# Order of VectorE and ScalarE work in an exact recurrence, its last step and the start of the feed-forward part

**Profile.** How to read it: one execution, slowest core, us unless ns; L and a number is a source line. 1 busy time by engine, 2 the same in 40 slices (tenths; PEclk the granted TensorE clock), 3 DMA queues, 4 the chain that set the end, 5 groups by cost and what they waited for, 6 DMA issues and landing times. The chain is left out here.

```text
span 481.2 us, 4559 instructions; the slowest of 8 cores (477.4 to 481.2 us)
## 1 busy us (share of the span) xinstructions
PE 317.8 (66%) x1417; PEld 231.0 (48%) x1417; DVE 428.5 (89%) x661; ACT 385.3 (80%) x765; POOL 76.7 (16%) x47
## 2 busy tenths in 40 slices
PE   2937775775853856956947956948838913689904
PEld 2836664665642643643633643744624701455404
DVE  8998798899998997599999899999979776699995
ACT  6677588598799597898997898998797987766930
POOL 0152130140113160140140140140110110000000
PEclk9986795885986597987986987976977976679965
DMA  7300000000000000000000000000000000000000
GB/s 200 137 1 1 0 1 0 0 2 1 1 0 0 0 2 1 0 0 1 1 0 0 2 0 1 1 1 0 1 1 1 1 0 0 22 0 1 0 0 22
DMA packets 2041, 4.86 MB, mean 10 GB/s; under 512 B 480, under 2 KB 1120, under 8 KB 1888
## 3 DMA queue, kind: packets, MB, share of 16 engines
q1 hardware_dynamic: 2016, 4.56, 3.3%
HBM read 4.30 MB, written 0.26 MB: 9 GB/s over the span
## 5 line engine op out<-in xcount | busy, mean ns | idle before, releaser
L552 ACT ACTIVATE x_links<-x_links 128x383 f32<-128x383 f32 x168 | 85.9, 542 | 0.0
L341 POOL TENSOR_SCALAR x_links<-x_links 128x1016 f32<-128x1016 f32 x22 | 37.5, 1704 | 292.8 <-DVE x_links L765 194.2
L775 DVE TENSOR_REDUCE h_sums<-h_links 128x8 f32<-128x3064 f32 x22 | 72.5, 3338 | 0.9 <-ACT h_links L539 0.9
L431 PE MATMUL side<-hs_all,wT 128*128 128x512 f32 x96 | 53.7, 680 | 28.3 <-ACT gate L585 26.6
L385 PE MATMUL x_prod<-x_diag,st_hh 128*128 128x256 f32 x88 | 40.0, 454 | 22.9 <-ACT x_grid_part L519 22.8
L765 DVE TENSOR_TENSOR_SCAN x_links<-keep,x_grid_part 128x1024 f32<-128x1024 f32 x22 | 50.3, 2286 | 0.2 <-ACT x_grid_part L519 0.2
L765 DVE TENSOR_TENSOR_SCAN h_links<-keep,h_grid_part 128x1024 f32<-128x1024 f32 x22 | 49.0, 2272 | 0.2
L526 ACT COPY x_links<-x_prod 128x512 f32<-128x512 f32 x44 | 37.6, 863 | 11.8 <-PE x_prod L385 11.0
L532 ACT ACTIVATE x_links<-x_links 128x512 int8<-128x512 uint8 x22 | 42.7, 1942 | 0.7
L371 PE MATMUL x_prod<-ones,bias_in 128*128 128x512 f32 x44 | 26.2, 594 | 23.2 <-DVE st_all L746 8.7
L585 ACT ACTIVATE gate<-side,scale 128x512 f32<-128x512 f32 x48 | 33.1, 707 | 10.0 <-PE side L431 9.7
(11 more groups left out here) (191 smaller groups left out, 934.0 us busy)
## 6 DMA issues: line engine op xcount, KB each, us to landing
hs_all<-in_xT_all SPq DMA_DIRECT2D x1, 2048.0 KB, 12.2
gate<-in_w_ffn SPq DMA_DIRECT2D x1, 576.0 KB, 13.2
gate<-in_x_rep SPq DMA_DIRECT2D x1, 352.0 KB, 3.5
gate<-in_wx_rep SPq DMA_DIRECT2D x1, 256.0 KB, 4.3
gate<-in_wh_rep SPq DMA_DIRECT2D x1, 256.0 KB, 5.1
xT_own<-in_xT_own SPq DMA_DIRECT2D x1, 256.0 KB, 13.4
x_own<-in_x_own SPq DMA_DIRECT2D x1, 256.0 KB, 2.7
out<-x_own SPq DMA_DIRECT2D x2, 128.0 KB, 1.7
```

Of the source, the lines that this page charges most:

```text
L341: nc.gpsimd.tensor_scalar(minus_slots(c)[:, rows, 0:P - 1], prefix_slots(c)[:, rows, 0:P - 1], -1.0, 1.0, ALU.mult, ALU.mult).then_inc(neg ...
L431: nc.tensor.matmul(side[n % SIDE_BANKS][:, :], wT[:, j, m, :], token_chunk(c), start=True, stop=True).then_inc(y_ready, 1)
L552: nc.scalar.activation(row, row, ACT.Copy, accum_out=sums[X][:, n:n + 1]).then_inc(x_rows_summed, 1)
L775: return v.tensor_reduce(sums[H][:, rows], links[H][:, rows, 0:CHAIN - 1], AX.X, ALU.add)
```

**Timings so far.**

| what | value |
| --- | --- |
| median of 3 executions | 484.81 us (484.31 to 485.09) |
| profiled execution | 482.99 us; span of its slowest core 481.2 us |
| VectorE (DVE) busy | 428.5 us, 89% |
| ScalarE (ACT) busy | 385.3 us, 80% |
| TensorE (PE) busy | 317.8 us, 66% |
| one row of x folded on ACT (L552, and the read of its sum) | 542 ns + 221 ns, 0.50 us from one row to the next |
| eight rows folded on DVE (L775) | 3338 ns |
| magnitudes of one third of gate on DVE (L1239, L1240) | 1.15 us + 2.29 us |
| clip and rounding of the own gate on DVE (L1282, L1283) | 1.03 us + 0.97 us |
| sig of the own rows on ACT (L1187) | starts at 456.75 us, 1.57 us |
| the second block starts | 412.9 us |

**Task.**

```python
xw = jnp.einsum('ntd,dh->nth', x, Wx) + b
def step(prev_h, xw_t):
    next_h = jnp.tanh(xw_t + prev_h @ Wh)
    return (next_h, next_h)
_, hs = jax.lax.scan(step, h0, jnp.swapaxes(xw, 0, 1))
...
def act_qdq(x):                       # 16 bits, one scale for the whole tensor
    qmax = 2.0 ** (ACT_BITS - 1) - 1.0
    scale = jnp.maximum(jnp.max(jnp.abs(x)) / qmax, 1e-12)
    return jnp.clip(jnp.round(x / scale), -qmax - 1.0, qmax) * scale
...
x = act_qdq(x)
up = act_qdq(x @ lpbq_dequant(w_up).T)
gate = act_qdq(x @ lpbq_dequant(w_gate).T)
sig = fixed_qdq_u16(jax.nn.sigmoid(gate))
gate = act_qdq(gate * sig)
o = act_qdq(gate * up)
return o @ lpbq_dequant(w_down).T
```

**Patch.**

- In steps 1 to 10 both halves of x's prefix are scanned ahead of h's spread; before, the second half came behind it. In step 0 the weight parts of h come ahead of x's scans.
- In steps 1, 3, 4, 9 and 10 the last 2, 3, 2, 3 and 2 rows of x are folded in one VectorE instruction and no longer on ScalarE. In step 0 ScalarE folds the late rows of x earlier.
- The second byte pass of a step stands behind the step's last side slots.
- The bias is taken off the tokens at the head of step 4, ahead of x's scans.
- At the end of the first block, six of the eight magnitude passes move into steps 9 and 10, and the gate tiles of step 10 alternate with the sigmoids. gate_abs has a buffer of its own.
- In the second block ScalarE makes the magnitudes of the second third of gate; the own gate times sig is made ahead of the last large product, and ScalarE makes its integers with one copy in place of VectorE's two instructions.

```diff
         GATE_STEPS = (PEAK_STEP, PEAK_STEP + 1, PEAK_STEP + 2)
+        EARLY_MAGNITUDES = (range(0, 5), range(5, 6), range(6, NCH))
         TOKEN_PARTS = 4
...
         diag = [[sb(f"x_diag{i}", [P, G, OWN, K], F32R) for i in range(2)], [sb("h_diag", [P, G, OWN, K], F32R)]]
-        grid_part = [shared["x_grid_part"], sb("h_grid_part", [P, OWN, P])]
+        grid_part = [sb("x_grid_part", [P, OWN, P]), sb("h_grid_part", [P, OWN, P])]
         keep = sb("keep", [P, OWN // 2, P])
...
         ROWS_BESIDE_GRID = (0, 0, 1, 2, 4)
+        VECTOR_ROWS = {1: 2, 3: 3, 4: 2, 9: 3, 10: 2}
         X_ORDER = ((1, HALVES[0]), (0, HALVES[1]), (1, HALVES[1]))
...
                 elif t in GATE_STEPS:
-                    for n in gates_in_slot(t, slot):
-                        gate_tile(n)
+                    if slot == 0 and GATE_STEPS.index(t):
+                        for n in EARLY_MAGNITUDES[GATE_STEPS.index(t) - 1]:
+                            early_magnitude(n)
+                    if t < EXACT - 1:
+                        for n in gates_in_slot(t, slot):
+                            gate_tile(n)
                 else:
...
-                act.wait_ge(prefix_ready[X], PARTS * EXACT)
+            def early_magnitude(n):
+
+                act.wait_ge(gate_copied, n + 1)
+                s = slice(n * CH, (n + 1) * CH)
                 nc.scalar.activation(shared["gate_abs"][:, s], gate[:, s], ACT.Abs).then_inc(early_magnitudes, 1)
...
                     make_x_odd(0, 1)
+                    fold_x(0, OWN // 2, OWN)
                 if more_x:
...
                 side_work(t, slot)
-                fold_x(t, OWN // 2, OWN)
+                if t:
+                    fold_x(t, OWN // 2, OWN - VECTOR_ROWS.get(t, 0))
                 for part, half in X_ORDER:
...
                             (x_low if part else x_grid)(t + 1, g)
-                    if more_x and part:
-                        make_x_odd(t + 1, HALVES.index(half))
+                    if more_x and part and half == HALVES[0]:
+                        make_x_odd(t + 1, 0)
                 for slot in range(slot + 1, SLOTS_PER_STEP):
                     side_work(t, slot)
-            for n in range(NCH):
-                early_sigmoid(n)
+                if more_x:
+                    make_x_odd(t + 1, 1)
+                if t == EXACT - 1:
+                    late_gates = [n for slot in range(SLOTS_PER_STEP) for n in gates_in_slot(t, slot)]
+                    for n in range(NCH):
+                        early_sigmoid(n)
+                        if n < len(late_gates):
+                            gate_tile(late_gates[n])
+                    for n in EARLY_MAGNITUDES[2]:
+                        early_magnitude(n)
...
+            def fold_last_x(u, n):
+
+                dve.wait_ge(x_made_odd, PARTS * (u + 1))
+                dve.wait_ge(negated[X], PARTS * (u + 1))
+                v.tensor_reduce(sums[X][:, OWN - n:OWN], links[X][:, OWN - n:OWN, 0:CHAIN - 1], AX.X, ALU.add) \
+                    .then_inc(x_rows_summed, n)
+
             def add_bias(u):
...
                         state_peak(2 * t - 1)
-                elif t == FIRST_TILE_STEP:
-                    unbias_tokens(range(TOKEN_PARTS))
                 elif step_tiles(t - 1):
...
             for t in range(EXACT):
+                if t == FIRST_TILE_STEP:
+                    unbias_tokens(range(TOKEN_PARTS))
                 if t:
-                    prefix_sums(X, t, 0)
+                    for i in range(PARTS):
+                        prefix_sums(X, t, i)
                 dve.wait_ge(quarters_ready, t + 1)
...
                 if t == 0:
+                    weight_parts(H)
                     dve.wait_ge(keep_ready, 1)
                     prefix_sums(X, 0, 0)
-                    weight_parts(H)
-                prefix_sums(X, t, 1)
                 if t == 0:
+                    prefix_sums(X, 0, 1)
                     input_pieces(slice(1, EXACT))
...
                 weights_side(t)
+                if t in VECTOR_ROWS:
+                    fold_last_x(t, VECTOR_ROWS[t])
                 add_bias(t)
...
     SIGMOID_STEPS = (M - 1) * NCH // 2
+    MAGNITUDE_STEPS = NCH // 2
     with ExitStack() as ctx:
...
         own_y, own_y_copied = sem("own_y"), sem("own_y_copied")
-        sig_ready = sem("sig_ready")
+        sig_ready, magnitude_ready = sem("sig_ready"), sem("magnitude_ready")
         own_tokens_ready = sem("own_tokens_ready")
...
         own_sig, own_o = sem("own_sig"), sem("own_o")
+        own_products, own_gs_integers = sem("own_gs_products"), sem("own_gs_integers")
         down_ready, summed, stored = sem("down_ready"), sem("summed"), sem("stored")
...
+            def magnitude(n):
+                m, s = chunk(n)
+                nc.scalar.activation(gate_abs[m][:, s], gate[:, m, s], ACT.Abs).then_inc(magnitude_ready, 1)
+
             def upper(n):
...
                     sigmoid(NCH + 2 * i + 1)
+                    if i < MAGNITUDE_STEPS:
+                        magnitude(NCH + 2 * i)
+                        magnitude(NCH + 2 * i + 1)
                 else:
...
             own_values("up", UP)
+            act.wait_ge(own_products, 1)
+            nc.scalar.activation(own_int["gate"], flat(own["gate"][:, :, :]), ACT.Copy, scale=inv[:, GS:GS + 1]) \
+                .then_inc(own_gs_integers, 1)
...
                     dve.wait_ge(sig_ready, m * NCH)
+                if m == 1:
+                    dve.wait_ge(magnitude_ready, NCH)
                 op(v.tensor_scalar(sig_int[:, m, :], sig[m], 65536.0, 65535.0, ALU.mult, ALU.min))
...
             gate_sig(0)
-            for m in range(1, M):
-                magnitudes(m)
+            magnitudes(M - 1)
             for m in range(1, M):
...
+            def own_gate_sig():
+
+                dve.wait_ge(own_sig, 1)
+                op(v.tensor_scalar(own_int["sig"], own_values["sig"], 65536.0, 65535.0, ALU.mult, ALU.min))
+                dve.wait_ge(own_integers["gate"], 1)
+                v.tensor_tensor(own_values["gate"], own_int["gate"], own_int["sig"], ALU.mult).then_inc(own_products, 1)
+
             def gs_up(m):
+                op(v.tensor_scalar(gs_int[:, m, :], sig[m], inv[:, col(GS)], None, ALU.mult))
+                if m == M - 1:
+                    own_gate_sig()
                 dve.wait_ge(up_copied, (m + 1) * NCH)
-                op(v.tensor_scalar(gs_int[:, m, :], sig[m], inv[:, col(GS)], None, ALU.mult))
                 loose(v.tensor_tensor_reduce(out=sig[m], in0=up_abs[:, m, :], in1=gs_int[:, m, :], op0=ALU.mult,
...
             quantise_own(own_tokens, HS).then_inc(own_tokens_ready, 1)
-            for m in range(1, M):
-                gs_up(m)
+            gs_up(1)
+            gs_up(M - 1)
             settle()
...
-            dve.wait_ge(own_sig, 1)
-            op(v.tensor_scalar(own_int["sig"], own_values["sig"], 65536.0, 65535.0, ALU.mult, ALU.min))
-            dve.wait_ge(own_integers["gate"], 1)
-            op(v.tensor_tensor(own_values["gate"], own_int["gate"], own_int["sig"], ALU.mult))
-
-            op(v.tensor_scalar(own_values["gate"], own_values["gate"], inv[:, col(GS)], -QMAX - 1.0, ALU.mult, ALU.max))
-            op(v.tensor_scalar(own_int["gate"], own_values["gate"], QMAX, None, ALU.min))
+            dve.wait_ge(own_gs_integers, 1)
             dve.wait_ge(own_integers["up"], 1)
...
         shared["x_links"] = ctx.enter_context(nc.sbuf_tensor("x_links", [P, OWN * CHAIN], F32))
-        shared["x_grid_part"] = ctx.enter_context(nc.sbuf_tensor("x_grid_part", [P, OWN, P], F32))
-        shared["gate_abs"] = shared["x_grid_part"][:, :, :].rearrange("p n k -> p (n k)").bitcast(I16)[:, 0:T * P]
+        shared["gate_abs"] = ctx.enter_context(nc.sbuf_tensor("gate_abs0", [P, T * P], I16))[:, :]
         shared["sig"] = [shared["x_links"][:, 0:T * P]]
...
```

**Predicted.** VectorE was taken to bound the exact steps (89% busy), ScalarE alone the first block's end. 484.8 - 7.8 (end) - 5 (fold) + 1 (scans) - 0.5 (second block) = 472.5 us; for overlap 473.5 us was forecast, range 469 to 479 us.

**After the run.** Run time went down by 0.78%.

The changed kernel takes 480.89 us, median of 4 executions (480.61 to 481.51); the kernel before took 484.95 us in the same comparison. The ratio is 0.9922, with a 95% interval of 0.9903 to 0.9942: faster by 0.8%, where 2.3% was forecast, and outside the forecast range of 469 to 479 us. One of the 4 executions of the kernel before (495.3 us), and one of the last kernel of the experiments (488.22 us), were disturbed ones, 2 to 4% longer than the others of their kernel; the ratios leave them out.

The account below looks back on a forecast made before the run.

Parts of the forecast that it names:

- this price: Exact steps, second scan ahead of the spread: gains of about 5 us against losses of about 6 us, 1 us lost.
- the other chain that the prediction named: Three steps without idle time: the spread comes 2.28 us later and ScalarE, which bounds them, loses up to 2.28 us.
- h's earlier scan: Step 5: a scan fits VectorE's 4.72 us wait, so h's scan could start 1.3 us ahead of 204.70.
- The end of the first block: VectorE idles 8.3 us there; ScalarE should end about when the tanh does, a gain of 7.8 us.
- The folding of x and step 0: Exact steps: rows folded on VectorE free ScalarE; five such steps and step 0's earlier fold could give 5 us.
- The second block: VectorE sheds 3.44 and 2.0 us, but most of the gain becomes a wait: 0.5 us is left.
- The way to the other side: Exact steps: early quarters make each scan cost 1.0 us in all ten, fold gains vanish: 489 us; slower, chance 0.02.

Follow-up runs that it names:

- the last kernel of the experiments: Changed kernel with x's second scan behind h's spread and the second byte pass back ahead of the last side slots: median 472.03 us, ratio 0.9738.

**Why the prediction was wrong.**

**Main cause: the second scan ahead of the spread.** In each exact step VectorE hands h's spread to TensorE and ScalarE. The change put the second of x's two scans ahead of it, to fill idle time of VectorE there. The prediction priced this as a loss of 1 us: gains of about 5 us, with those of the moved byte pass, against losses of about 6 us. The scan costs 13.3 us (12.5 us by the ratios to the kernel before): with it alone put back behind the spread the kernel takes 467.6 us, where the whole change takes 480.89 us. Put ahead in the kernel before, with nothing else changed, it makes 484.05 us into 492.55 us. The change without it would have been 3.4% faster, better than forecast.

**The step that failed is this price: a loss in three steps only, set off by gains in the steps in which VectorE had waited.** The traces show two errors in it:

- Where VectorE does not wait, the scan costs its whole length, and there were five such steps, not three. With the scan behind, steps 1 to 4 and 9 take 163.0 us on the slowest core, with it ahead 175.3 us (10.0 to 13.1 us more over the eight cores, so 2.0 to 2.5 us a step in the median). h's scan itself comes only 0.9 us later (step 2, core 0), as forecast. What counts is the other chain that the prediction named, with up to 2.28 us: ScalarE waits for the grid sums 23.4 us in these five steps against 11.6 us. In step 2 its grid copy comes 6.41 us after the first scan's start instead of 4.22 us. Behind the spread the scan costs nothing, since it runs while TensorE and ScalarE make what h's scan needs.
- Where VectorE waits for the quarters, filling the wait gains little. Steps 5 to 8 and 10 take 179.3 us together on the slowest core with the scan ahead and with it behind, though the wait there falls from 10.8 to 5.1 us; on the seven other cores the scan ahead gains 0.9 to 1.8 us in the five steps together. In step 5 TensorE reaches the quarters 6.98 us after its last wait for ScalarE, without a gap, in both kernels: the work ahead of them in its program, side work above all, sets their time. For the other four steps this is argued from that one. The prediction had booked 1.3 us for h's earlier scan in that step alone; the step is 0.3 to 1.7 us shorter, but step 10 is longer on some cores.

**Why five steps and not three: the waits were read from one core of the kernel before and held to stay.** The prediction counted three steps without a wait for the quarters (3, 4 and 9). The same change removed the wait in steps 1 and 2, which had been 2.66 and 1.77 us on the core that was read. That of step 2 went by moving the byte pass behind the side slots (put back, it makes step 2 36.3 us instead of 32.3 us on core 3), and that of step 1 by what is left, the changes in step 0, which no run tried alone. Step 5, whose wait of 4.72 us was the example, had such a wait on two of eight cores only. With the scan ahead alone it is 1.5 us longer on core 3, which had none, so the kernel before loses in four steps there. That fits 8.5 us of loss on the kernel before and 13.3 us in the changed one.

**The end of the first block** was forecast at 7.8 us, as ScalarE should end when the tanh does. The wait of VectorE there fell from 8.3 to 2.4 us, so by 5.9 us. The mechanism was right and the size too large: ScalarE needs 12.05 us behind the fold, waiting 0.9 us for gate tiles on the way, and the tanh is done 2.1 us ahead of it. In the metric the end alone gave 4.0 us (479.97 us against 484.02 us), since the slowest core then took 70.5 us for its second block instead of 68.2 us.

**The folding of x and step 0** were forecast at 5 us together. The kernel with the scan behind the spread is 12.4 us faster than the one with the end alone (467.6 against 480.0 us). Of this 2.7 us are the byte pass; the other 9.7 us hold the folding, step 0, and whatever the early bias and the new second block cost or gave. In the median of the cores the exact steps end 7.3 us earlier by the folding, step 0 and the early bias (395.5 us against 402.8 us), so this term was too small. VectorE's wait for x's rows fell from 13.9 to 3.3 us as foreseen. It was luck that this error stood against that of the scan: without it the forecast would have missed by more than 7.4 us.

**The second block** was forecast at a gain of 0.5 us, as most of what VectorE sheds would turn into waits. Those waits came: 1.4 us for the own steps and 2.2 us for the own sig on every core, and 3.9 us for the magnitudes of up on the two slowest (0.8 us or less on the six others). The block takes 66.6 us on most cores, where it took 68.2 us before, but 70.5 us on the slowest core, on which more of the own steps (those of the recurrence for the core's own rows) ran at a low clock of TensorE: 0.53 was granted from 424.8 to 438.4 us. With the old second block the whole kernel takes 478.0 us, so on the setting core the new one lost instead of gaining. How much of that is which cores draw the slow steps isn't settled: with the end of the first block alone changed, the old block takes 70.5 us on three cores too.

**The way to the other side** that the prediction named, a relieved ScalarE that lets the quarters come early so that each scan delays the spread, is what happened in five steps. It was priced at 1.0 us a step and in ten steps, and given next to no weight.

**Open:** with the bias taken off the tokens behind h's scans of step 4 again, and not at its head, the kernel takes 478.35 us, 2.5 us less; but the exact steps of the median core end at 403.1 us either way, and only the slowest core is shorter. Why steps 4 and 5 together take 73.9 us on core 3 where they took 69.5 us, and still 72.8 us with the scan behind, was not settled. They took 71.8 us before on the two cores with a wait in step 5, so part of the difference was there before the change.

**What to carry to other kernels.**

Before moving work into an engine's idle time, ask what ended the idle time and whether that chain would finish earlier: 5.7 to 7.8 us of filled waiting gained 0 to 1.8 us here, while 2.2 us put ahead of a handover were lost in each of five steps. Work that nobody waits for belongs behind the instruction that hands over to other engines, in the time in which they answer. And when one change removes a wait and another fills it, price the second with the first already made, and look whether the wait is there on every core.

**What the runs showed of the hardware.**

GpSimd's negation of x's first half takes longer when VectorE scans at the same time. GpSimd's timeline of step 2 on core 0 in the changed kernel, where the first negation starts in the second scan (which ends at about 89.9 us):

```profile
87.90 3.48 POOL L343 TENSOR_SCALAR x_links<-x_links 128x1016 f32<-128x1016 f32 x1 [18.30 <-DVE x_links L784]
97.62 1.61 POOL L343 TENSOR_SCALAR x_links<-x_links 128x1016 f32<-128x1016 f32 x1 [6.24 <-DVE h_links L784]
```

And with the second scan behind the spread, where it runs beside the spread:

```profile
86.04 1.62 POOL L343 TENSOR_SCALAR x_links<-x_links 128x1016 f32<-128x1016 f32 x1 [18.03 <-DVE x_links L784]
```

The first takes 3.48 us against 1.62 us; 2.0 us of it lie beside the scan, and the rest, 1.5 us, is about the length of one negation alone. The scans keep their length (4.47 us for two). The Trainium skill, page "SBUF — State Buffer", section "SBUF: two separate sides", says that a VectorE operation with two inputs in SBUF and a GpSimd operation that reads SBUF exclude each other for the whole instruction. The scan reads two SBUF tensors, and the spread one beside a PSUM tensor, so this trace agrees. No wait of ScalarE or VectorE for the negation shows in the traces, so it seems to have cost no time here; no run tried it alone, as the negations are short again in the kernel with the scan behind the spread.

In the second block a step of the recurrence for the core's own rows takes 2.56 us at a granted clock of 0.53 and 1.30 us at 1.00 (core 3 of the changed kernel). Of the 20 intervals between these steps 8 are longer than 2.2 us on two cores and 5 on six, and the block takes 70.5 us on the two and 66.5 to 67.2 us on the six. That is about half of the spread of the cores, 471 to 479 us; the rest had come up in the exact steps, which end between 402.3 and 406.0 us.
